# Adjacency of a graph layer rebuilt: 16 destinations a slot, contiguous keys, slots worked from last to first

## The edit

A slot's window has 16 destinations instead of 32, so that there are 80 windows, 492 slots and 160 keys a slot. Two windows (a "super") share a PSUM bank, one after the other in it. The keys of eight slots are compared in one instruction and each slot's keys lie side by side; operands are laid out in equal pairs. The one-hot sources are also made eight at a time, in the same steps (62). The slots are worked from the last to the first, and so are tiles, degrees and sources. ScalarE and VectorE copy every second bank each. All statistics of x are VectorE's. ScalarE squares four blocks of W1 at the stage's end, none within it. Conv 1 goes over source tiles 9 to 0; of its first two blocks, tiles 9 to 1 (9 to 5 of the second) are multiplied before or while tile 0 is finished.

```diff
-W = 32
+W = 16
 NWIN = NT * P // W
-WPT = P // W
+SUP = 2 * W
+NSUP = NT * P // SUP
...
-KG = 4
-KRING = 16
+KG = 8
+KRING = 32
 SRING = 48
...
-ACT_STATS = 5
-STATS_AT = by_group((2 + 7 * t, t) for t in range(ACT_STATS))
-BN_AT = by_group((4 + 7 * (t - ACT_STATS), t) for t in range(ACT_STATS, NT))
...
+VECTOR_LATER, SCALAR_LATER = 4, 1
+TAKE_V_AT = by_step((super_end(u) + VECTOR_LATER, u) for u in range(NSUP - 2, -1, -2))
+TAKE_A_AT = by_step((super_end(u) + SCALAR_LATER, u) for u in range(NSUP - 1, -1, -2))
+STATS_AT = by_step((2 + 2 * t, t) for t in range(NT))
+BATCHES = ((8, 10), (6, 8), (4, 6), (2, 4), (1, 2))
+HI_AT = by_step(zip((27, 29, 34, 36, 41, 43, 48, 50, 55), range(NT - 1, 0, -1)))
-SQ_A = 2
+SQ_A = 4
...
-        key_hot = c.take(KRING * KEYS).rearrange("p (g n s) -> p g n s", s=KG, n=KEYS)
+        key_hot = c.take(KRING * KEYS).rearrange("p (g s n) -> p g s n", s=KG, n=KEYS)
...
# VectorE
-                    V.tensor_tensor(key_hot[:, g % (KRING // KG)], key_iota,
-                                    slot_key[:, KG * g:KG * g + KG].unsqueeze(1).to_broadcast([P, KEYS, KG]),
-                                    ALU.is_equal).then_inc(S_["key_made"], 1)
+                    V.tensor_tensor(key_hot[:, st % (KRING // KG)].rearrange("p s (n two) -> p s n two", two=2),
+                                    iota_pairs, slot_key[:, KG * g:KG * g + KG, :].unsqueeze(2)
+                                    .to_broadcast([P, KG, KEYS // 2, 2]), ALU.is_equal).then_inc(S_["key_made"], 1)
+                    for u in TAKE_V_AT.get(st, ()):
+                        take(u)
...
# ScalarE
+                for st in range(NG):
+                    if st + AHEAD < NG:
+                        source_hots(st + AHEAD)
+                    for g in OUT_AT.get(st, ()):
+                        degree_out(g)
+                    for g in HI_AT.get(st, ()):
+                        source_hi(g)
+                    for u in TAKE_A_AT.get(st, ()):
+                        take(u)
...
+                for i in range(2):
+                    square(i)
+                act.wait_ge(S_["rest_zero"], 1)
+                take_rest(0, wbank[(NSUP - 1) % WBANKS], 1)
+                degree_out(0)
+                for i in range(2, SQ_A):
+                    square(i)
+                source_hi(0)
...
# TensorE
-                        ins = T.matmul(bank[j][:, 0:KEYS], src_hot[:, n % SRING, :],
-                                       key_hot[:, n % KRING // KG, :, n % KG],
-                                       start=(n == WFIRST[w]), stop=False, skip_group_check=True)
+                        ins = T.matmul(b[:, h * KEYS:(h + 1) * KEYS], src_hot[:, KG * st % SRING + n % KG, :],
+                                       key_hot[:, st % (KRING // KG), n % KG, :], start=(i == 0), stop=False,
+                                       skip_group_check=True)
...
+                for t in (9, 8):
+                    sources_ready(t)
+                    t1_part(0, t, (1, 2), t == 9, False)
+                taken(0)
+                subtract(0, wbank[(NSUP - 1) % WBANKS])
+                for t in (9, 8):
+                    t1_part(0, t, (0,), t == 9, False)
+                for t in (7, 6):
+                    sources_ready(t)
+                    t1_part(0, t, (0, 1, 2), False, False)
...
+                degrees(0, (adj, adj_rest))
...
+            for t in range(NT - 1, 4, -1):
+                t1_part(1, t, (0, 1, 2), t == NT - 1, False)
```

More of the change, by code:

```diff
@@ L87 @@
 NBLK = -(-NSLOT // P)
-REST_WINS = [w for w in range(NWIN) if P * WSLOTS[w] + 1 > 2048]
-REST_TILES = 1 + max(REST_WINS) // WPT
-assert REST_WINS == list(range(WPT * REST_TILES))
+REST_SUPS = [u for u in range(NSUP) if P * max(WSLOTS[2 * u:2 * u + 2]) + 1 > 2048]
+assert REST_SUPS == [0]
 FSLOT = 24
+FG = FSLOT // KG
 NF = -(-NSLOT // FSLOT)
-SG = 8
-NSG = -(-NSLOT // SG)
 AHEAD = 2
@@ L109, in feature_pieces, with by_step, step_of, super_end @@
     return out
-def by_group(pairs):
+def by_step(pairs):
     out = {NG: []}
-    for group, item in pairs:
-        out.setdefault(min(group, NG), []).append(item)
-    return out
-def tile_ends(tiles, later):
-    return [(WFIRST[WPT * g + WPT + (g < REST_TILES)] // KG + later, g) for g in tiles]
-ACT_STATS = 5
-STATS_AT = by_group((2 + 7 * t, t) for t in range(ACT_STATS))
-BN_AT = by_group((4 + 7 * (t - ACT_STATS), t) for t in range(ACT_STATS, NT))
[L128 to L136, removed]
-SQ_A = 2
[L138 to L142, removed]
+    for step, item in pairs:
+        out.setdefault(min(step, NG), []).append(item)
+    return out
+def step_of(n):
+    return NG - 1 - n // KG
+def super_end(u):
+    return step_of(WFIRST[2 * u])
+def taken_before(u, by_vector):
+    return sum(1 for v in range(u, NSUP) if (v % 2 == 0) == by_vector)
+VECTOR_LATER, SCALAR_LATER = 4, 1
+TAKE_V_AT = by_step((super_end(u) + VECTOR_LATER, u) for u in range(NSUP - 2, -1, -2))
+TAKE_A_AT = by_step((super_end(u) + SCALAR_LATER, u) for u in range(NSUP - 1, -1, -2))
+TAIL = 1
+STATS_AT = by_step((2 + 2 * t, t) for t in range(NT))
+POOL_LO = 4
+BATCHES = ((8, 10), (6, 8), (4, 6), (2, 4), (1, 2))
+DEG_AT = by_step((super_end(SPT * g) + 3, g) for g in range(NT - 1, 0, -1))
+OUT_AT = by_step((super_end(SPT * g) + 4, g) for g in range(NT - 1, 0, -1))
+HI_AT = by_step(zip((27, 29, 34, 36, 41, 43, 48, 50, 55), range(NT - 1, 0, -1)))
+SQ_A = 4
 SIM_LATER = 5
-SQ1_AT = {0: range(SQ_A, SQ_A + 4), 1: range(SQ_A + 4, SQ_A + 9), 2: range(SQ_A + 9, 2 * FT)}
+SQ1_AT = {0: range(SQ_A, SQ_A + 4), 1: range(SQ_A + 4, SQ_A + 8), 2: range(SQ_A + 8, 2 * FT)}
 W1_AT = {f: range(*v) for f, v in {3: (0, 2), 4: (2, 5), 5: (5, 9), 6: (9, 12), 7: (12, 16)}.items()}
@@ L214, in build @@
         start16, ends16 = c.take(2), c.take(2 * CG).rearrange("p (k j) -> p k j", k=2)
-        slot_key = c.take(NG * KG)
-        key_iota = c.take(KG * KEYS).rearrange("p (n s) -> p n s", s=KG)
+        slot_key = c.take(NG * KG * 2).rearrange("p (s two) -> p s two", two=2)
+        key_iota = c.take(KEYS)
         key_col = c.take(CROWS, F32)
@@ L297, in build @@
         bank = [psum[:, i * 512:(i + 1) * 512] for i in range(8)]
-        score = [psum[:, i * 512:(i + 2) * 512] for i in (5, 3)]
+        score = [psum[:, i * 512:(i + 2) * 512] for i in (0, 4)]
+        wbank = [bank[i] for i in (6, 2, 3)]
         rest_dram = nc.dram_tensor("adj_rest_dram", (P, NT * NT * P), F16, kind="Internal").ap()
@@ L433, in _ @@
             with sp.If(bad == 0):
[L434 to L437, removed]
+                for q in range(NF):
+                    if q >= 2:
+                        sp.wait_ge(S_["score_made"], NG - FG * (NF - 1) + FG * (q - 2))
+                    for b, r0, n, at in feature_pieces(NF - 1 - q):
                         sp.wait_ge(S_["feat_out"], b + 1)
                         for k in range(3):
[L440 to L443, removed]
+                            sp.dma_start(feat_rows[k:k + 1, q % 2, at:at + n * P], feat_blk[r0:r0 + n, b, k, :])\
+                                .then_inc(feat_in[q % 2], 16)
             with sp.Else():
-                for i in range(2, SQ_A + 2):
-                    load(i)
+                sp.wait_ge(S_["flag_set"], 1)
             second_x = [i for i, l in enumerate(loads) if l[:2] == ("split", "Wpd")][2]
-            for i in range(SQ_A + 2, len(loads)):
+            for i in range(2, len(loads)):
                 if i == second_x:
@@ L502, in sources @@
                 invert_std(glink)
[L503 to L507, removed]
+                lo = NT - 1
+                for b0, b1 in BATCHES:
+                    gp.wait_ge(S_["degree_out"], NT - b0)
+                    glink(factors(gp, glink, b0, b1))
+                    for g in range(b1 - 1, b0 - 1, -1):
                         x_val(g)
-                    while lo < min(first - 1, POOL_LO):
+                    while lo >= max(b1, POOL_LO):
                         source_lo(lo)
-                        lo += 1
-                for g in range(lo, POOL_LO):
-                    source_lo(g)
+                        lo -= 1
             rest_f32 = adj_rest.rearrange("p t d -> p (t d)").bitcast(F32)
@@ L645, in x_stats, with isd_diagonals @@
                 V.tensor_scalar(xss[0:m, t:t + 1], mv[0:m, 1:2], float(D), None, ALU.mult).then_inc(S_["bn_made"], 1)
+            def isd_diagonals(q):
+                j = 2 - q
+                if q < 2:
+                    dve.wait_ge(S_["xval_made"], NT - SPT * j)
+                else:
+                    dve.wait_ge(S_["bcast_made"], 1)
+                for i in range(4 * j, min(4 * j + 4, NT)):
+                    ins = V.tensor_scalar(val[:, q % 2, (i % 4) * P:(i % 4 + 1) * P], ident[:], isd[:, i:i + 1],
+                                          None, ALU.mult)
+                ins.then_inc(S_["diag_made"], 1)
             def short_path():
@@ new lines, in short_path, with take @@
```

(142 more changed lines are left out.)

272 lines of the change are left out of this document (102 added, 170 removed).

## What the kernel has to compute

```python
x, src, dst            # x [1250, 1024], 40000 edges, dst sorted ascending (dst ~ 1250 u^2)
h = layernorm(x)
src, dst = [src, loops], [dst, loops]
deg = segment_sum(1, dst);  isd = rsqrt(max(deg, 1))
# twice, with W1 [1024, 1500] and a relu, then W2 [1500, 1024]:
out[d] = isd[d] * sum over edges (s -> d) of isd[s] * (h @ W)[s] + b
x = x + out
x = x + ffn(layernorm(x))
```

## The kernel as it stood

| what | us |
| --- | --- |
| median of 3 runs (847.72 to 850.02) | 848.22 |
| span of the profiled execution | 847.7 |
| TensorE busy in the span | 799.1 (94%) |
| VectorE, ScalarE, GpSimd busy | 365.7, 334.6, 107.8 |
| first and last score matmul of the adjacency stage start at | 25.2, 166.8 |
| first conv 1 matmul of the chain that ended last starts at | 176.53 |
| statistics of five tiles on VectorE (6.4 + 1.0 + 0.8 + 0.7) | 8.9 |

### One profiled run, no edit

The page is one execution under the profiler, slowest core; times in us unless marked ns, Lnnn a source line. Parts: engine busy times, 40 slices in busy tenths (PEclk is TensorE's granted clock), DMA queues, the critical chain, the costliest instruction groups (busy, mean ns, idle before and its releaser), DMA issues.

```text
span 847.7 us, 10902 instructions
## 1 busy us (share of the span) xinstructions
PE 799.1 (94%) x4346; PEld 415.1 (49%) x4346; DVE 365.7 (43%) x709; ACT 334.6 (39%) x639; POOL 107.8 (13%) x113
## 2 busy tenths in 40 slices
PE   2999999989799799999999999999979999989997
PEld 0455555545355455555554444445435567534443
DVE  7776666763336411123431100100675656953221
ACT  1665556526645375565661312411223226300000
POOL 8002342630000000000000000000560010210000
PEclk9999999989899899999999999999989999989999
DMA  8000000033523422212310012200921013011111
GB/s 300 6 4 3 5 21 22 2 157 97 166 75 109 154 66 84 87 56 75 115 60 20 14 63 75 75 13 1 390 65 64 1 51 109 1 50 50 49 50 44
DMA packets 20695, 60.40 MB, mean 71 GB/s; under 512 B 4282, under 2 KB 7139, under 8 KB 20380
## 3 DMA queue, kind: packets, MB, share of 16 engines
q1 hardware_dynamic: 18396, 46.51, 17.1%
q0 software_dynamic: 2240, 13.05, 3.8%
HBM read 50.83 MB, written 8.40 MB: 70 GB/s over the span
## 4 chain that ended last, share of the span: by engine, by line
PE 76%; DVE 10%; ACT 6%; DMA 4%; issue 2%; POOL 1%; SPq 0%; ACTq 0%; DVEq 0%; POOLq 0%
PE psum L1571 18%; PE psum L1548 17%; PE psum L1427 13%; PE psum L1661 10%; PE psum L1599 8%; DMA stage<-in_W 4%; PE psum L1487 3%; PE psum L1390 3%; DVE arena L734 2%; ACT junk L1164 2%; DVE arena L886 1%; ACT arena L1044 1%; ACT arena L1161 1%; ACT junk L1022 1%; PE psum L1591 1%
## 5 line engine op out<-in xcount | busy, mean ns | idle before, releaser
L1548 PE MATMUL psum<-arena 128*128 128x417 f16 (+3 forms) x864 | 156.9, 343 | 4.5 <-DVE arena L755 4.5
L1571 PE MATMUL psum<-arena 128*128 128x512 f16 (+1 forms) x720 | 155.9, 379 | 0.0
L1427 PE MATMUL psum<-arena 128*128 128x320 f16 x418 | 129.0, 459 | 0.1
L1548 PEld LDWEIGHTS psum<-arena 128*128 128x128 f16 (+1 forms) x864 | 86.8, 101 | 73.6 <-DVE arena L755 4.9
L659 DVE TENSOR_TENSOR arena<-arena 128x1280 f16<-128x1280 f16 x105 | 92.7, 897 | 46.3 <-PE psum L1427 46.2
L1571 PEld LDWEIGHTS psum<-arena 128*128 128x128 f16 (+1 forms) x720 | 72.2, 100 | 82.7
L1661 PE MATMUL psum<-arena 128*128 128x512 f16 (+1 forms) x480 | 107.6, 385 | 0.6 <-DVE arena L903 0.6
L1487 PE MATMUL psum<-adj,arena 128*128 128x417 f16 (+2 forms) x480 | 90.4, 350 | 3.3 <-issue 3.3
L1599 PE MATMUL psum<-arena,adj 128*128 128x512 f16 (+3 forms) x400 | 89.9, 385 | 0.0
L1661 PEld LDWEIGHTS psum<-arena 128*128 128x128 f16 (+1 forms) x480 | 48.8, 102 | 57.9 <-issue 3.6
L1487 PEld LDWEIGHTS psum<-adj,arena 128*128 128x128 f16 (+1 forms) x480 | 47.8, 100 | 44.7 <-issue 8.7
(11 more groups left out here) (243 smaller groups left out, 673.1 us busy)
## 6 DMA issues: line engine op xcount, KB each, us to landing
stage<-in_W SPq DMA_DIRECT2D x32, 384.0 KB, 3.2
stage<-in_W SPq DMA_DIRECT2D x22, 512.0 KB, 3.3
arena<-in_x SPq DMA_DIRECT2D x18, 512.0 KB, 10.4
stage<-in_WT SPq DMA_DIRECT2D x12, 512.0 KB, 3.6
out<-arena POOLq DMA_DIRECT2D x9, 512.0 KB, 2.9
adj_rest_dram<-arena POOLq DMA_DIRECT2D x1, 3200.0 KB, 11.4
arena<-adj_rest_dram POOLq DMA_DIRECT2D x1, 3200.0 KB, 14.5
stage<-in_WpdT SPq DMA_DIRECT2D x16, 135.5 KB, 2.3
```

The costliest lines, as they stand in the source:

```text
L1427: ins = T.matmul(bank[j][:, 0:KEYS], src_hot[:, n % SRING, :], key_hot[:, n % KRING // KG, :, n % KG], start=(n == WFIRST[w]), stop=False, ...
L1548: ins = T.matmul(bank[3 * (mt % 2) + j][0:m, 0:n], w1_slot[mt][:, wp, k, 0:m], t1T[tp][:, k, n0:n0 + n], start=(k == 0 and q == 0), stop=( ...
L1571: ins = T.matmul(bank[2 * (t % 3) + j][0:m, :], hT[hp][0:K, k, t * P:t * P + m], w2_slot[k][0:K, wp, j * 512:(j + 1) * 512], start=(k == 0 ...
```

## Timing with the edit

The edit saved 4.5% of the run time.

The kernel takes 811.06 us (median of four runs, 806.62 to 813.61) against 848.72: a ratio of 0.9547, 95% interval 0.9509 to 0.9584. The profiled execution is the fastest of the four, with a span of 804.8 us against 847.7.

What follows compares the result with a forecast made beforehand. The prediction took TensorE's key matmuls to bound the adjacency stage. From 848 us it took 37 for the stage, 8 for the wait before conv 1 and 2 for W1's squares: 801 us, range 785 to 820 us.

Steps and rivals of the forecast that it cites:

- a cheaper key matmul: Adjacency stage: contiguous reads bring TensorE to 65 to 75 us, so that it stops being the bound.
- yardstick of 0.25 us: Conv matmul of 417 columns beside the adjacency stage: about 0.25 us, against 284 ns for a key matmul.
- the forecast of 108 us for TensorE: Adjacency stage: TensorE's need with key matmuls at half the old price, 142 ns, and score matmuls at 78 ns.
- The stage's term: Adjacency stage: 103 us where 140 were, 37 us less, as engines' work does not overlap fully.
- The tail's term: Before conv 1: working backwards leaves only tile 0 to finish, so most of the 9.5 us goes, 8 us.
- The squares' term: After the adjacency stage: two W1 squares fewer are worth perhaps 2 us.
- The strongest way to a slower end: Adjacency stage: pairwise broadcast makes compares 1.8 us, not 0.9; with late feature rows, 855 us; chance of slower 0.04.

## Afterwards

### Why the prediction was right on the whole, and where its sum was off

**The main cause, a cheaper key matmul, is shown.** The stage that builds adj was bound by TensorE's key matmuls, whose keys lay four f16 elements apart. The change brought one of them from 284 to 70 ns, they stopped being the bound, and the stage fell from 147.1 to 98.6 us. At 320 keys four apart a matmul took 284 ns; with the keys side by side, and besides only the compare that writes them adapted, it took 136 ns, and the kernel 810.9 us (ratio 0.9568, 0.9549 to 0.9587) where the whole change gave 811.1 (0.9547, 0.9509 to 0.9584). At 160 keys it was 144 ns with the step of four and 70 ns without. So a key costs 0.89 to 0.90 ns apart and 0.43 to 0.44 side by side: the reading by steps doubled the price. The prediction had read this from the profile: key matmuls out of proportion to a conv matmul of 417 columns. Its yardstick of 0.25 us was itself too long: it was taken right behind a standstill, at a granted clock of 0.72, and at the full clock twelve conv matmuls take 2.13 us, 178 ns each or 0.43 ns a column, as contiguous keys do.

The Trainium skill, "TensorE: Matmul & The Clock Gate", section "Back-to-back issue gap", gives the gap of a matmul by itself at the full clock as its columns over 2.4 per ns plus 2.5 ns, which is, as an estimate, 136 ns for 320 and 69 ns for 160; of streams of weight loads and matmuls, as these are, it says that this counts too much at many columns. The trace agrees with the formula for contiguous keys (136 and 70 ns). The Trainium skill's "SBUF — State Buffer", section "Door 1: The DMA port swizzle (why `[64,N]` ≈ `[32,N]`)", says that elements of two bytes (bf16) can be stepped over up to eight at no cost. For TensorE's moving operand in f16 these runs show otherwise: a step of four doubled the time, 284 against 136 ns, and the measurement decides.

**Contiguity and half the columns are two ways to the same saving.** With the whole change but the keys four apart the kernel took 813.7 us (0.9600, 0.9580 to 0.9620): halving the slots' columns alone is nearly enough, as the forecast of 108 us for TensorE at half the old price implied, and neither adds on top of the other what these runs can measure. Either lifts TensorE's bound so far that the stage ends at 130 or 131 us. With both it ended at 128.2 us in the profile of the kernel after, and at 129.9 to 133.6 in three kernels with the same stage. What holds it there is first VectorE with compares and statistics, to 62 us, as forecast, and then GpSimd's chain of scales, products and subtractions, which the forecast had only as something that may hold ScalarE up: with three of its six subtractions moved to VectorE the stage ended at 123.5 us.

**The stage's term: right in kind, too small.** Forecast were 103 us in place of 140, 37 us less. Measured were 98.6 in place of 147.1, 48.5 less. Of the 11.5 us between them, 7.1 are the stage before: the 140 took the last score matmul (166.8 us) for the end of the stage, and the last window closes at 172.3. The other 4.4 lie within what profiles of the same stage differ by (98.6 to 103.8 us). On the other side, the first score matmul came 4.4 us later (29.6 against 25.2), a term that the sum didn't have: the edges' features of the last slots, now wanted first, come from the last block to be gathered, and TensorE waited up to 4.8 us for their DMA in that profile. It came at 27.6 to 29.8 us in all six profiles that work from the last slot, and at 24.7 and 25.2 in the two that don't. That this is the reason was not tried.

**The tail's term failed: 8 us less were forecast, 2.9 us more came.** The prediction took the 9.5 us between the last score matmul and conv 1 for time that conv 1 could fill while tile 0 is finished. In some 5.5 us of them TensorE was still busy with the stage's own matmuls, and in the 4.2 us left it stood idle for 3.6. Filling the gap could give no more than these, since all 480 matmuls of conv 1 still stand ahead of the next product, h. Nor did GpSimd's last sources hold conv 1 up: GpSimd's last subtraction ended at 177.2 us, after conv 1's start at 176.5. From the end of the stage to h it took 103.5 us before and 106.4 after. TensorE's work in it stayed (93.5 and 93.1 us), its idle time grew from 10.0 to 13.4 us. Two waits made up nearly all of it:

- The standstill where the program leaves the stage's branch, which took back what the reversed order gave. It was 3.1 us before, ahead of conv 1, and 7.4 us after, behind conv 1's first 24 matmuls. With the 3.2 MB store of the remainder held back it was 3.0 us, and 7.2 to 7.7 in the five profiles in which the store ran at that time: the store makes it longer. That TensorE waits for its code there is inferred. In the time of the kernel, holding the store back did not come out clear of the noise (806.5 us, 0.9484 to 0.9520).
- The wait for W1's norm, which the change left as it was: 6.1 us before, 5.9 after. ScalarE's program squares the blocks of W1 in lots, behind the scaling of conv 1's first blocks, and TensorE takes the norm behind its fourth block. With four more squares done in ScalarE's idle time at the end of the stage the wait was gone, h came 98.2 us after the stage's end, and the kernel took 800.9 us (0.9437, 0.9412 to 0.9461), the forecast time. Beside the wait, TensorE's work up to h fell by 2 us, from 93.1 to 91.0: behind the wait the granted clock had been 0.53 in the mean of 6 us. This wait also takes up part of what is gained ahead of it: with the store held back it grew to 8.4 us. With the second block's 30 matmuls put behind the first block it fell to 3.4 us, and h started 3.3 us earlier.

**The squares' term, 2 us, can't be told.** From the first square behind conv 1's first block to the end of TensorE's wait for the norm it took 33 us with fourteen squares left, before as well as with contiguous keys alone, and 28 to 31 with twelve, but the wait itself was near 6 us in the kernel before and in the kernel after. The squares and the loads of W1 between them, which the prediction let stay, were worth more than the two squares that it counted: four more of them early gave some 8 us up to h.

**The forecast against the measurement.** The terms erred in opposite directions: the stage gave 11.5 us more than forecast; the late start took 4.4, the tail came out 10.9 worse, the squares' 2 us can't be told from conv 1's growth, and the rest gave 1.7 (-47 - 11.5 + 4.4 + 10.9 + 2 - 1.7 = -42.9). That the sum came within 10 us of the 811.1 measured is thus in part luck; that TensorE's key matmuls were the bound and would stop being it was not. The profiled execution gained 42.9 us and the median 37.7, as the profiled one is the fastest of four spread over 7 us; where these 7 us come from was not settled, but the stage alone differs by about 5 us between profiles of the same stage. The strongest way to a slower end didn't come: the compare over pairs takes 817 ns in the median, the form before 825 (in the mean 990 and 897).

### What to carry to other kernels

When a matmul's busy time is out of proportion to its columns, compare its time per column with another matmul in the same trace, and look at the step of its moving operand before resizing the work: here one re-ordering of a tile did all that a rebuild did. Take the yardstick where the granted clock is the same. When a stage stops being bound by one engine, the next chains are often just behind it, so two cures of the same price don't add up. Work that is moved into a gap saves only the idle time of the engine that has to do it (3.6 of the 9.5 us here), and other waits of that engine can take it back: add up its idle time from the stage's end to the next product, wait by wait, and move the instruction that ends the longest.

### What the hardware showed beside this

- A compare on VectorE takes 809 ns at least and 817 in the median, but up to 2.75 us; long ones seen here stand beside GpSimd's work on whole tiles, which was not tested by itself. In the kernel after (timelines of VectorE and GpSimd), a compare that began at 96.26 us took 1.42 us while GpSimd multiplied a tile:

```profile
96.26 1.42 DVE L684 TENSOR_TENSOR arena<-arena 128x1280 f16<-128x1280 f16 x1
```
```profile
95.36 3.38 POOL L503 TENSOR_SCALAR arena<-arena,cols 128x1024 f32<-128x1024 f32 x2
```

- After the standstill the clock was lower. Windows of the kernel after: with the standstill, with the twelve conv matmuls behind it, after these, and behind the wait for W1's norm (us, busy of TensorE, its weight loads, VectorE, ScalarE and GpSimd with counts, TensorE's granted clock, DMA share, GB/s):

```profile
130.00:140.70 10.70, 3.26 (x36) 1.96 (x34) 3.77 (x14) 3.48 (x8) 0.69 (x1) 0.81 1.00 378
140.70:144.30 3.60, 3.59 (x14) 1.79 (x15) 0.00 (x0) 0.00 (x0) 0.00 (x0) 0.62 0.61 218
144.30:150.00 5.70, 5.70 (x37) 3.13 (x36) 0.93 (x5) 0.38 (x1) 0.00 (x0) 1.00 0.02 5
189.00:195.00 6.00, 6.00 (x20) 2.88 (x21) 3.08 (x9) 4.93 (x12) 0.00 (x0) 0.53 0.25 69
```

The granted clock fell around the standstill, was 0.62 in the mean of the 3.6 us behind it, and then full again: the lower level (1.2 of 2.4 GHz) for most of that time. Twelve matmuls took 3.61 us there and 2.13 us at full clock, so that the gap of 7.4 us cost about 1.5 us more, as an estimate. Behind the wait of 5.9 us for W1's norm it was 0.53 over 6 us, in which 20 matmuls were done.
